# Field lookups of a recommendation tower: which tables are looked up on TensorE, and when

## The diff under test

Lanes are spread and compared for 16 groups ahead of tile 0's last transposes, for two more right after them, and for the last one in a tick; before, each group of tile 2 had its lanes in the ticks. Groups 12 and 13 of tile 2 are looked up ahead of the ticks, and 14 to 17 in them, each step of a group a tick apart. A new group 18 looks up four small tables (eight blocks each) of tile 3, so that GpSimd fetches 35 tables for tile 3 and no longer 39. The one-hot matrices of tile 2 lie in the buffer of tile 0's. The idle turns of TensorE become four times 8 (and 10), where they were five times 13 (and 10), each behind another count of added groups. The copies of tiles 1 and 3 begin one tick later (9 and 10, where they were 8 and 9).

```diff
@@ -49,22 +49,25 @@
 PICK_GROUPS = len(TABLE_GROUPS)
 PICKED = 4
 
-EARLY_GROUPS = PICK_GROUPS
-EARLY_ADDED = 5
-LEAD_GROUPS = PICK_GROUPS + EARLY_GROUPS
-
+LAST_PICKED = 4
+ALL_GROUPS = PICKED_TILES * PICK_GROUPS + 1
+
+
+LEAD_GROUPS, LEAD_ADDED = 2 * PICK_GROUPS + 2, 2 * PICK_GROUPS + 1
+LEAD_LANES = 2 * PICK_GROUPS + 4
 PICK_TICKS = 2
-PICKS_FROM, BLOCKS_AT = 1, 3
-
-
-FIRST_IDLE_TURNS, IDLE_TURNS, LEFT_IDLE_TURNS = 10, 13, 10
+PICKS_FROM, BLOCKS_AT = 2, 3
+
+
+FIRST_IDLE_TURNS, IDLE_TURNS, LEFT_IDLE_TURNS = 10, 8, 10
+IDLE_AFTER = (8, 11, 12, 13)
 
 COPY_D = 10
 
 PRODS, HIS, LOS = 3, 3, 3
 RING = 6
 REMAINDER_LAG, LAG = 1, 2
-PREPARE_AT = {1: 8, 2: 6, 3: 9}
+PREPARE_AT = {1: 9, 2: 6, 3: 10}
 SPLIT_AT = 10
 FILL, FIRST_FILL = 2.3, 0.8
 SUM_GROUP = 2
@@ -94,23 +97,28 @@
 
 def early_steps():
 
-    groups = range(PICK_GROUPS, LEAD_GROUPS)
-    steps = [("lanes", groups[0], 0, 0)]
-    for i in groups:
-        steps += [("lanes", i + 1, 0, 0)] * (i + 1 < LEAD_GROUPS) + [("pick", i, 0, 0)]
-    adds = [[("mask", i, 0, 0), ("add", i, 0, 0)] for i in groups]
-    wraps = [("wrap", 0, part, 0) for part in range(2)]
-    steps += wraps[:1] + sum(adds[:EARLY_ADDED], []) + [("idle", 0, 0, 0)] + wraps[1:] + [("fold", 0, 0, 0)] + sum(adds[EARLY_ADDED:], [])
-    steps += [("left", 0, g, 0) for g in range(2)] + [("idle", 0, 1, 0)] + [("keep", 0, g, 0) for g in range(2)]
-    return steps + [("twist", 0, i, 0) for i in range(TWISTED)] + [("highs", 0, 0, 0)]
+    second, third = PICK_GROUPS, 2 * PICK_GROUPS
+    steps = [("lanes", second, 0, 0)]
+    for i in range(second, third):
+        steps += [("lanes", i + 1, 0, 0), ("pick", i, 0, 0)]
+    steps += [("wrap", 0, 0, 0), ("lanes", third + 1, 0, 0), ("idle", 0, 0, 0), ("pick", third, 0, 0), ("lanes", third + 2, 0, 0)]
+    steps += [("idle", 0, 1, 0), ("pick", third + 1, 0, 0), ("lanes", third + 3, 0, 0)]
+    for i in range(second, LEAD_ADDED):
+        steps += [("mask", i, 0, 0), ("add", i, 0, 0)]
+    steps += [("idle", 0, 2, 0), ("idle", 0, 3, 0), ("wrap", 0, 1, 0), ("fold", 0, 0, 0)]
+    for i in range(LEAD_ADDED, LEAD_GROUPS):
+        steps += [("mask", i, 0, 0), ("add", i, 0, 0)]
+    steps += [("left", 0, g, 0) for g in range(2)] + [("idle", 0, len(IDLE_AFTER), 0)] + [("keep", 0, g, 0) for g in range(2)]
+    steps += [("twist", 0, i, 0) for i in range(TWISTED)] + [("highs", 0, 0, 0)]
+    return steps + [("lanes", i, 0, 0) for i in range(LEAD_LANES, LEAD_LANES + 2)]
 
 
 def pick_steps(at):
 
-    steps = []
-    for kind, lag in (("lanes", 0), ("pick", 1), ("mask", 2), ("add", 3)):
+    steps = [("lanes", i, 0, 0) for i in range(LEAD_LANES + 2, ALL_GROUPS) if at == i - LEAD_LANES - 1 - PICKS_FROM]
+    for kind, lag in (("pick", 0), ("mask", 1), ("add", 2)):
         n, rest = divmod(at - lag, PICK_TICKS)
-        if rest == 0 and 0 <= n < PICKED_TILES * PICK_GROUPS - LEAD_GROUPS:
+        if rest == 0 and 0 <= n < ALL_GROUPS - LEAD_GROUPS:
...
-    picks = [(t, f) for t in range(PICKED_TILES) for f in range(n_small)]
+    last_tables = range(TABLE_GROUPS[LAST_PICKED][0], sum(TABLE_GROUPS[LAST_PICKED][:2]))
+    picked_fields = [range(n_small)] * PICKED_TILES + [last_tables]
+    picks = [(t, f) for t, fs in enumerate(picked_fields) for f in fs]
 
     groups = [slice(t * n_small + a, t * n_small + a + n) for t in range(PICKED_TILES) for a, n, _ in TABLE_GROUPS]
+    groups.append(slice(PICKED_TILES * n_small, len(picks)))
+    assert len(groups) == ALL_GROUPS
+
+    def group_kind(i):
+
+        return TABLE_GROUPS[i % PICK_GROUPS if i < PICKED_TILES * PICK_GROUPS else LAST_PICKED]
...
 
+        def hot_place(i):
+
+            t = i // PICK_GROUPS
+            return ("all", t) if t in (0, 2) else ("later", i % 2)
+
         def one_hot(i):
-
-            n = groups[i].stop - groups[i].start
-            return first_hot[:, groups[i], :] if i < PICK_GROUPS else later_hot[i % 2][:, 0:n, :]
+            first, n, _ = group_kind(i)
+            kind, k = hot_place(i)
+            return first_hot[:, first:first + n, :] if kind == "all" else later_hot[k][:, 0:n, :]
+
+        def one_hot_before(i):
+
+            kind, k = hot_place(i)
+            if kind == "all":
+                return PICK_GROUPS - 1 if k else None
+            return max((u for u in range(i) if hot_place(u) == (kind, k)), default=None)
 
         def lane_bank(i):
 
-            return (turn_bank, top_bank)[i % 2 if i < LEAD_GROUPS else 0]
+            return (turn_bank, top_bank)[i % 2]
+
+        def pick_place(i):
+
+            if i >= LEAD_GROUPS:
+                return PICK_BANKS
+            return (i + 1) % (PICK_BANKS if i < 2 * PICK_GROUPS else 2)
 
         def pick_bank(i):
-
-            return spare_banks[(i + 1) % PICK_BANKS] if i < LEAD_GROUPS else top_bank
-
-        def last_lanes(i):
-
-            return i - 2 if i < LEAD_GROUPS else i - 1
-
-
-
-        turn_fill, wide_fill, lane_fill, lanes_first = {}, ({}, {}), {}, {}
+            return (spare_banks + [top_bank])[pick_place(i)]
+
+        def pick_before(i):
+
+            return max((u for u in range(i) if pick_place(u) == pick_place(i)), default=None)
...
@@ -449,9 +476,9 @@
         def wait_fields(engine, t, part):
 
             fs = part_fields(part)
-            if part == 0 and n_picked[t]:
-                engine.wait_ge(small_picked, PICK_GROUPS * (t + 1))
-            dmas = sum(len(range(max(n_picked[u], fs.start), fs.stop)) for u in range(t % 2, t + 1, 2))
+            if part == 0:
+                engine.wait_ge(small_picked, min(PICK_GROUPS * (t + 1), ALL_GROUPS))
+            dmas = sum(f not in picked_fields[u] for u in range(t % 2, t + 1, 2) for f in range(fs.start, fs.stop))
             if dmas:
                 engine.wait_ge(gathered[t % 2][part], 16 * dmas)
 
@@ -526,7 +553,9 @@
                 if t >= 2:
                     for copied in tripled_ready:
                         pool.wait_ge(copied, 2 * (t - 1))
-                for f in range(n_picked[t], FIELDS):
+                for f in range(FIELDS):
+                    if f in picked_fields[t]:
+                        continue
                     nc.gpsimd.indirect_dma_start(
...
@@ -572,8 +602,9 @@
                 t, f = picks[g.start]
                 n = g.stop - g.start
                 if t >= 2:
+
                     for copied in tripled_ready:
-                        dve.wait_ge(copied, 2 * (t - 1))
+                        dve.wait_ge(copied, 2 * (t - 2) + 1)
...
             def keep_gram(s):
 
                 _, t, q, _ = s
+                if t == 0 and q == 0:
+                    act.wait_ge(picks_full, PICKED_TILES * PICK_GROUPS)
                 if t == 1 and q == 0:
...
                 act.wait_ge(apart_ready, i + 1)
-                if i >= PICK_GROUPS + 2:
-                    act.wait_ge(picks_full, i - 1)
+                if one_hot_before(i) is not None:
+                    act.wait_ge(picks_full, one_hot_before(i) + 1)
...
@@ -894,15 +927,14 @@
 
             def turn_idly(s):
 
-                if s[2] == 1:
-                    for at in range(LEFT_IDLE_TURNS):
-                        transpose(turn_bank[:, at % QUAD * TILE:(at % QUAD + 1) * TILE], eye_sb[:, :], eye_sb[:, :])
-                    return
-                pe.wait_ge(one_hot_ready, LEAD_GROUPS)
-                for n in range(PICK_GROUPS + 1, PICK_GROUPS + EARLY_ADDED + 1):
-                    pe.wait_ge(small_picked, n)
-                    for at in range(IDLE_TURNS):
-                        transpose(turn_bank[:, at % QUAD * TILE:(at % QUAD + 1) * TILE], eye_sb[:, :], eye_sb[:, :])
+                if s[2] == len(IDLE_AFTER):
+                    bank, turns = turn_bank, LEFT_IDLE_TURNS
+                    pe.wait_ge(one_hot_ready, LEAD_LANES)
+                else:
+                    bank, turns = pick_bank(IDLE_AFTER[0] - 1), IDLE_TURNS
+                    pe.wait_ge(small_picked, IDLE_AFTER[s[2]])
+                for at in range(turns):
+                    transpose(bank[:, at % QUAD * TILE:(at % QUAD + 1) * TILE], eye_sb[:, :], eye_sb[:, :])
...
             def turn_x1(s):
                 _, t, q, _ = s
                 pe.wait_ge(x1_out, QUADS * t + q + 1)
-                pe.wait_ge(one_hot_ready, lanes_first[s])
+                pe.wait_ge(one_hot_ready, ALL_GROUPS)
...
@@ -1099,10 +1131,8 @@
             def spread_lanes(i):
 
                 g = groups[i]
-                if last_lanes(i) >= 0:
-                    pe.wait_ge(one_hot_ready, last_lanes(i) + 1)
-                if i >= LEAD_GROUPS:
-                    wait_bank(turn_out, lane_fill[i])
+                if i >= 2:
+                    pe.wait_ge(one_hot_ready, i - 1)
                 for p in range(g.start, g.stop):
                     n = p - g.start
                     last = mm(lane_bank(i)[:, n * TILE:(n + 1) * TILE], eye_bf[0:len(picks), p:p + 1].to_broadcast([len(picks), 128]),
@@ -1113,11 +1143,11 @@
                 g = groups[i]
```

(50 more changed lines are left out.)

## The computation

```python
e = jnp.stack([tbl_0[ids[:, 0]], ..., tbl_38[ids[:, 38]]], axis=1)      # 512 x 39 x 16
for W in (W0, W1):                                                    # layers of 128 maps
    z = jnp.einsum('bmd,bnd->bdmn', X0, Xi).reshape(B, D, M0 * mi)    # X0 = e, Xi = e, then layer 1
    Xi = jnp.einsum('bdp,po->bod', z, W)
z = jnp.sum(jnp.concatenate([X1, X2], axis=1), axis=-1)               # 512 x 256
h = jnp.maximum(jnp.concatenate([z, dense_ctx], axis=1) @ W_top1 + b_top1, 0.0)
h = jnp.maximum(h @ W_top2 + b_top2, 0.0)
y = h @ W_top3
```

## Baseline

| what | value |
|---|---|
| time, median of 3 runs | 241.03 us (239.18 to 243.03) |
| the profiled execution: its time, and its span | 241.97 us, 240.1 us |
| TensorE (PE) busy | 223.0 us, 93% of the span |
| VectorE (DVE) busy | 164.3 us, 68% |
| ScalarE (ACT) busy | 119.0 us, 50% |
| GpSimd (POOL) busy, all of it the 99 indirect DMAs | 122.4 us, 51% |
| mean granted clock of TensorE | 0.979 of full speed |
| chain that ended last | POOL 49%, PE 31%, issue 14% |

### Profiler output for the unedited kernel

The page is one execution under the profiler, slowest core; times in us unless marked ns, Lnnn a source line. Parts: engine busy times, 40 slices in busy tenths (PEclk is TensorE's granted clock), DMA queues, the critical chain, the costliest instruction groups (busy, mean ns, idle before and its releaser), DMA issues.

```text
span 240.1 us, 4753 instructions
## 1 busy us (share of the span) xinstructions
PE 223.0 (93%) x1764; PEld 175.5 (73%) x1764; DVE 164.3 (68%) x203; ACT 119.0 (50%) x213; POOL 122.4 (51%) x103
## 2 busy tenths in 40 slices
PE   2979999997989899999999999579989999999996
PEld 1867984444644688988877798478857898877995
DVE  2399665787986999796869947097869958623101
ACT  1878031236124888644675835065777543564202
POOL 4777777777778878888888887600000000000000
PEclk9999999999799999999999999959999999999999
DMA  5999516666756667567765630104667562000000
GB/s 136 283 273 306 132 25 184 185 180 182 183 141 186 176 185 200 162 189 187 174 183 178 188 96 6 10 0 124 182 169 184 155 185 74 0 3 1 3 0 0
DMA packets 16295, 32.49 MB, mean 135 GB/s; under 512 B 5067, under 2 KB 7849, under 8 KB 16273
## 3 DMA queue, kind: packets, MB, share of 16 engines
q1 hardware_dynamic: 13104, 31.38, 45.3%
q0 software_dynamic: 3168, 0.82, 3.8%
HBM read 7.42 MB, written 0.00 MB: 31 GB/s over the span
## 4 chain that ended last, share of the span: by engine, by line
POOL 49%; PE 31%; issue 14%; POOLq 2%; DMA 2%; DVE 1%; ACT 1%; DVEq 0%; ACTq 0%
POOL emb L530 49%; PE sums L950 9%; PE top_bank L1068 8%; PE wides L1051 4%; POOLq L228 2%; PE wides L919 2%; PE turn_bank L960 1%; PE top_bank L1078 1%; DMA emb<-tbl,ids_sb 1%; PE turn_bank L1030 1%; DMA ids_sb<-ids 1%; PE top_bank L1088 1%; PE top_bank L1079 1%; PE turn_bank L980 1%; PE top_bank L1080 1%
## 5 line engine op out<-in xcount | busy, mean ns | idle before, releaser
L530 POOL DMA_INDIRECT emb<-tbl,ids_sb x99 | 122.2, 1234 | 32.6 <-issue 29.9
L642 DVE TENSOR_TENSOR prod_lo<-prod,prod_hi 117x1024 fp32r<-117x1024 f32 (+1 forms) x42 | 51.3, 1222 | 20.2 <-ACT prod_hi L752 20.1
L628 DVE TENSOR_TENSOR prod<-left,right 117x1024 f32<-117x1024 f32 (+1 forms) x42 | 51.2, 1218 | 3.9 <-PE sums L950 1.9
L752 ACT CAST prod_hi<-prod 117x1024 fp32r<-117x1024 f32 (+1 forms) x42 | 44.4, 1057 | 7.9 <-DVE prod L628 6.5
L1068 PE MATMUL top_bank<-gram,w_sb 128*128 128x128 f32 x312 | 38.0, 278 | 0.0
L1068 PEld LDWEIGHTS top_bank<-gram,w_sb 128*128 128x128 f32 x312 | 36.1, 192 | 1.8 <-issue 1.4
L950 PE MATMUL sums<-prod_hi,pair_hi 117*128 117x512 f32 (+1 forms) x84 | 37.2, 443 | 0.1
L950 PE MATMUL sums<-prod_hi,pair_lo 117*128 117x512 f32 (+1 forms) x84 | 33.2, 395 | 0.0
L950 PE MATMUL sums<-prod_lo,pair_hi 117*128 117x512 f32 (+1 forms) x84 | 33.2, 395 | 0.0
L789 ACT COPY gram<-wides 128x320 f32<-128x320 f32 x60 | 21.3, 440 | 16.8 <-PE wides L1051 16.8
L950 PE MATMUL sums<-prod,x 117*128 117x512 f32 (+1 forms) x56 | 28.6, 639 | 0.0
(11 more groups left out here) (114 smaller groups left out, 247.1 us busy)
## 6 DMA issues: line engine op xcount, KB each, us to landing
right<-left SPq DMA_DIRECT2D x155, 156.0 KB
emb<-tbl,ids_sb POOLq DMA_INDIRECT x99
gram<-small SPq DMA_DIRECT2D x3, 256.0 KB, 4.4
wt<-W_top SPq DMA_DIRECT2D x1, 768.0 KB
wt<-W_top SPq DMA_DIRECT2D x1, 512.0 KB
gram<-small SPq DMA_DIRECT2D x2, 240.0 KB, 3.1
x<-W_pairs SPq DMA_DIRECT2D x1, 409.5 KB
x<-W_mirror SPq DMA_DIRECT2D x1, 409.5 KB
```

What stands on the lines that cost most here:

```text
L530: nc.gpsimd.indirect_dma_start(emb[t % 2][:, f, :], None, tables[f], bass.IndirectOffsetOnAxis(ap=ids_sb[:, t, f:f + 1], axis=0)).then_inc ...
L628: nc.vector.tensor_tensor(to[rows, :], left[t % 2][rows, half(h)], factor[rows, :], ALU.mult).then_inc(products_ready, 1)
L642: nc.vector.tensor_tensor(prod_lo[n % LOS][rows, :], prod[n % PRODS][rows, :], prod_hi[n % HIS][rows, :].bitcast(F32), ALU.subtract).then_ ...
L752: copy(prod_hi[n % HIS][rows, :], prod[n % PRODS][rows, :]).then_inc(hi_ready, 1)
```

## Timing with the edit

Slower: a run takes 2.6% more time than it did.

| | before | after |
|---|---|---|
| time, median of 4 runs | 241.19 us (239.18 to 243.03) | 246.93 us (245.18 to 247.69) |
| ratio of the times | | 1.026, 95% interval 1.020 to 1.032 |
| the profiled execution: its time, and its span | 241.97 us, 240.1 us | 247.69 us, 245.9 us |
| mean granted clock of TensorE | 0.979 | 0.958 |
| GpSimd's indirect DMAs | 99 | 95 |

The change made the kernel slower by 2.6%.

What follows compares the result with a forecast made beforehand. It took TensorE to bound most of the span, and GpSimd's gathers the chain up to tile 3's copies. Sum: 241.0 - 6.3 - 2.5 + 1.7 = 233.9 us, between 230 and 238.5.

Steps and rivals of the forecast that it cites:

- The wait for gathers at tile 3: At tile 3's copies: four gathers fewer end the chain 5.0 us sooner; TensorE's wait and low clock go, 6.3 us.
- The later copies at tile 3: Ahead of tile 3's wait for gathers: copies a tick later put some 3 us more of contraction and fillers there.
- the other side: At tile 3's first products: TensorE could stand still 3 us and lose its clock; about 240 us; within 2% 0.19.
- Less work in tile 0's ticks: In tile 0's ticks: five groups' lanes and one group of picks go; gain 1 to 4 us, 2.5 likely.
- The work ahead of the ticks: Before tile 0's ticks: more masking, adding and comparing may cost 0.5 to 1 us; new lookups about 1 us.
- The rival: Set for the experiments: work ahead of tile 0's ticks is the cause; 245 to 247 us with both copies back.

## Afterwards

### Why the prediction was wrong

It forecast 233.9 us, 230 to 238.5, and 0.04 for slower by over 2%; the time was 246.93 us, against 241.19 before. The main cause of the measured outcome is that the change begins the copies of tiles 1 and 3 one tick later, so that the first products of these tiles wait for rotated copies (VectorE 17.1 us in all, where it was 7.0). With that alone put back to the old ticks, and everything else of the change kept, the kernel took 240.72 us in the median (238.5 in the mean of its two lower runs): 6.2 to 8.5 us less, with no run of the one within the range of the other. The kernel before took 241.82 us (240.37 to 243.61) beside it.

- **The wait for gathers at tile 3: right in what went, in part luck in why.** The prediction said that four gathers fewer would take away TensorE's wait of 4.0 us and the low clock behind it, 6.3 us in all. With the copies at their old ticks the stretch from tile 2's second half to tile 3's fell from 51.70 to 45.18 us, 6.5 us. The reason was not the forecast one throughout. The last gather was forecast 5.0 us earlier; it began 11.7 us earlier in the changed kernel (142.6 against 154.3), which is enough, but only 2.0 us earlier in the trace with the copies put back (152.3). There TensorE also came 4.3 us later, which covered the rest: with tile 3's fields copied at 155.3 and TensorE at its transposes at 153.4 us, as before, some 2 us of waiting would have stayed, by estimate from these two traces.
- **The later copies at tile 3: the step that failed.** The prediction counted the extra tick as 3 us more of work to hide the wait behind, and put what it might cost, a starvation for rotated copies, into the other side with a small chance. The tick was not needed for the wait, which went without it: with the copies at the old ticks and the last lanes moved too, the last gather began at 147.1, 7.2 us earlier than before, and the stretch took 45.23 us. The tick came out of the other work that lies over the time between the copy of left and its first use. That time did not shrink in any trace: 4.1 to 4.3 us from the end of the copy of left to the first product, before, after, and in the two variants with tile 3's later copies, and 4.5 and 4.8 us in the two with the copies put back. In the changed kernel VectorE waited all of it, 4.20 us, then 0.26, 0.64 and 0.69 us ahead of the next passes; TensorE had waits of 0.35, 0.31 and 0.72 us by then, and its granted clock was 0.54 from 180.5 to 188 us. Price: 50.00 against 45.18 us for that stretch, 4.8 us in the trace, 3.5 to 5.7 us by the times of the variants with and without (244.22 us with tile 1's copies alone put back). The kernel before with both copies a tick later took 49.30 us for it. The price was in the rows of before, which showed 4.1 us from the copy to the product and a wait of 1.5 us already.
- **The later copies at tile 1: a step left out.** Nothing was set down for them. The first product of tile 1 came at 76.49 us, where it came at 74.33 before and at 74.23 and 74.24 with tile 1's copies put back, and it waited 2.10 us for its rotated copy. With tile 1's copies alone put back the kernel took 244.22 us, 2.7 us less. In the traces the stretch from the first contraction to tile 1's second half took 66.96 us with the later copies, and 63.88, 61.08 and 64.71 us in three variants without. The fall of the clock at tile 1 is not theirs alone. In the changed kernel TensorE stood still for 2.47 us and then ran at a granted clock of 0.50 for 9.4 us; but with the copies of tiles 1 and 3 put back it fell there as well, behind waits of 4.05 and 2.49 us. So the first half of tile 1 took 25.4, 25.1 and 25.8 us in these three, 23.2 with tile 1's copies alone put back, where the clock held, and 21.6 before.
- **Less work in tile 0's ticks: the forecast 2.5 us were there, but not in the changed kernel.** Five groups of lanes and one group of picks did leave. From the first contraction to tile 1's first the kernel before took 41.4 us and the changed kernel 41.5. With the copies of tiles 1 and 3 put back it was 38.8, with tile 1's alone 37.9, with both and the last lanes moved 39.0: 2.4 to 3.5 us less than before. So by the traces the later copies of tile 1 took the gain away; a part may be a clock of 0.69 from 66 to 70 us in the changed kernel's trace, which the three others don't show there. Nor was it kept where it came: with both copies back the next products waited for rotated copies, TensorE stood still, 4.05 and 2.49 us, and in the first half of tile 1 more was lost at half the clock (3.6 and 4.2 us) than had been won. The prediction named the rotated copies as a limit, and set no price on what lies behind it. Part of the 2.4 to 3.5 us is also a late start made good: with the first contraction 1.4 us sooner, tile 1's first product came 0.6 us sooner (73.61 against 74.23).
- **The work ahead of the ticks: right in sign, its size shown only in part.** Forecast 1.7 us with the new lookups, measured 3.4 us at the first contraction. How much of that is the change's is open, as an execution of the kernel before with only its copies moved, which alters nothing up to there, came to its first contraction at 41.83 us and not at 37.95; of the four profiles with the changed start three have 41.27 to 41.38, and the one with the last lanes moved 39.87. Of the 3.4 us, 1.9 are three groups of lanes between the twists and the first contraction, with a wait of 1.39 us for ScalarE in them; 1.2 us were there when VectorE got its first data. Moving the last of these lanes behind the first contraction brought it 1.4 us forward and the end 0.6 us; in the times (238.79 us, 235.17 to 242.78, against 237.22 to 241.76 with the copies put back alone) it cannot be told.

The rival, that the work ahead of the ticks made the kernel slower, falls as the main cause, since that work was all there in the kernel with the copies put back. By the profiled executions that kernel is 2.2 us faster than the kernel before (237.9 against 240.1), which is 6.5 won at tile 3, 3.3 lost ahead of the first contraction and 0.9 between there and tile 1's second half. These are not three independent prices. In the kernel before TensorE stood still for 3.98 us at tile 3, so a delay of up to that ahead of it would have been absorbed there; with the wait gone, nothing at tile 3 absorbs it. This is argued from the traces, and no run tests it alone.

What stays open: why the clock fell where it did, since kernels with the same work up to tile 1 lost it at tile 0's first contractions in one execution and at tile 1 in another; and how much the later copies cost the kernel before as a whole. With them it took 245.77 us (245.13 to 247.91) against 241.82 (240.37 to 243.61), but its profiled execution had also lost 3.9 us in a stretch that the edit leaves alone.

The Trainium skill (DMA: Bandwidth & Descriptors, "Anatomy of one DMA — SWDGE (gpsimd) path") puts a fixed part of about 2.0 us on one DMA besides bytes over 436 GB/s. By it a rotated copy of 156 KB is estimated at 2.4 us. The page's fit is for GpSimd's path, and these copies are issued by SyncE, 0.74 us each. The first product of tile 3 needs two of them, so by estimate it would stand 2 x 0.74 + 2.4 = 3.9 us behind the copy of left; it stood 4.1 to 4.8 us behind it, which agrees in size. No run here measured one copy by itself.

### What to carry to other kernels

Before a stage is begun later to hide a wait ahead of it, look at what stands behind it: measure the time from its result to its first use (here 4.2 us of transfers), and count the work that is left to cover it in every tile that the shift touches. Take one remedy for one wait: here the wait went without the later tick in both variants that left it out. Before a wait is said to be cured, look when the engine reached it, as here being 4.3 us late hid part of it. Work taken out of a stage is worth nothing beyond the point where the next stage's first input comes at a DMA's pace; there it turns into waiting, and a wait of TensorE can cost its clock too.

### What the runs showed of the hardware

The same 95 gathers, issued without a pause, ended at quite different times: the last one started at 142.6, 145.0, 147.1 and 152.3 us in four kernels that differ only in when the copies and one group of lanes come. With 99 gathers it was 154.3 and 151.2 us in two kernels. The median of one was 0.94 to 0.95 us in all, and the longest 6.0 to 6.6 us in the four with 95. A forecast that needs the end of such a chain to a few us has to allow for that.

Waits of TensorE of 2.47, 4.05 and 2.49 us at tile 1's start were each followed by about 9 us at a granted clock of 0.50, and one of 0.69 us at the same place by none; but that execution had been at 0.50 from 42 to 46 us, in tile 0's first contractions, where the others were at 1.00. VectorE's first instruction came at 5.0 to 5.3 us in the four profiles of kernels with 61 rows of ids for the lookups and at 4.1 and 4.3 us in the two with 57; why, no run tells.
